# A decoder layer on eight cores: the order of rounding, statistics and weight splits in its head attention

## The chip, the cores and the metric

The kernel runs on 8 cores of one Trainium2 chip, as one program with the same code on each core and no exchange between them. Each core takes 2 of the 16 sequences. The time is that of the slowest core, in microseconds on the device; a profile shows one execution on the slowest of its cores, here core 3. The engines are TensorE (PE, with its weight loads PEld), VectorE (DVE), ScalarE (ACT), GpSimd (POOL) and SyncE (SP). Each runs its own queue of instructions in the order written, and they wait for each other with semaphores.

## The reference, cut to what matters

Three blocks follow one another, each with a residual and a layer norm behind it; the middle one is the block of this change.

```python
x = _layernorm(x + attn(x, ...))                 # rotary attention, heads of 8
x = _layernorm(x + xattn(x, ctx_2048, ...))      # the block of this change
x = _layernorm(x + ffn(x, ...))                  # experts

# xattn, 8 groups of 2 query heads of 128
ln_out = _ln(hidden_states, ln_w, ln_b)
q  = _ln(_fp8_linear_pertensor(ln_out, wq,  ...), qln_w,  qln_b)    # by head
k  = _ln(_fp8_linear_pertensor(ln_out, wk,  ...), kln_w,  kln_b)
v  = _fp8_linear_pertensor(ln_out, wv, ...)
core = _gqa(q, k, v)                                 # softmax(q k / sqrt(d)) v
qx = _ln(_fp8_linear_pertensor(ln_out, wqx, ...), qxln_w, qxln_b)
kx, vx = jnp.split(jnp.einsum('bsi,oi->bso', cond, w_kv_x), 2, axis=-1)
kx = _ln(kx, kxln_w, kxln_b)
xout = _gqa(qx, kx, vx)
catq = _div_clamp_fp8(jnp.concatenate([core, xout], axis=-1), proj_smooth)
return jnp.einsum('bsi,oi->bso', catq, wproj) * (proj_in_scale * proj_w_scale)
```

## The kernel before

A core holds its 2 sequences of 128 tokens. Stage A is the rotary attention, stage L the norm and the rounding of the inputs of the second block, stage B the second block ("head attention"), stage C the experts. The change lies in stage B.

Stage B goes over 8 units: 4 pairs of groups times 2 sequences. Each unit has two halves, so there are 16, numbered H or h from 0. An even half is the attention of the tokens to themselves (q, k, v), an odd half that to the context (qx, kx, vx). A half has 4 query heads and 2 key heads, each of 128 columns. The work of one half, with the engine that does it:

- TensorE projects the queries into one bank (`project_q`, L1084 and L1085) and the keys and values into another (`project_kv`; for a context half L1102 to L1104, on weights that were split in a high and a low part).
- VectorE takes the statistics of the 6 heads (`moments`, L971) and aggregates them (L975).
- GpSimd makes of them the reciprocal roots and the biases (`roots`, L853 to L856).
- ScalarE norms the 6 heads with these (`norm_q`, L910 and L914).
- TensorE turns queries and keys (L1112, L1120), ScalarE copies them out with the affine of the norm (`keep_qk`, L924, L927), and TensorE makes the scores (L1130).
- VectorE takes the maxima (`maxima`, L987), ScalarE the exponentials with their sums (`exps`, L934), VectorE the reciprocals of the sums (`sums`, L992), and GpSimd multiplies the weights by these in two steps (`weights`, L863).
- TensorE turns the weights (`turn_p`, L1139), ScalarE copies them (`keep_p`, L940), TensorE weighs the values (`weigh`, L1146), and VectorE divides by the smoothing factors into a 16-bit tile (`scaled`, L997).

When both halves of a unit are there, VectorE rounds them together to 8-bit steps: `rounding_begins` is `fp8_magic` with its three passes over 1024 columns (L644, L645, L646), `rounding_adds` one pass (L1009), and `rounding_ends` the last one (L1012, which writes `catq`). TensorE multiplies this by the projection's weights (`out_product`, L1161), and VectorE adds the result to the residual (`add_out`, L1017).

The halves are pipelined by an order written out by hand: in the step of half H each engine's loop has pieces of half H and of its neighbours. On VectorE the step of an odd half H (from 5 on) is: maxima of H, the residual's sum of an earlier unit, `scaled` of H-1, `sums` of H, the statistics of half H+3, and the beginning of the rounding of unit (H-3)/2. The step of an even half is: maxima of H, `scaled` of H-1, the adding pass of the rounding, `sums` of H, the statistics of H+3, the last pass of the rounding. From half 13 on there are no statistics left.

On GpSimd the step of a half is: the two steps of the weights, then loads where they fall due (L821, L824, L1286), then the roots of half H+3, and in halves 0, 1, 2, 3, 6 and 7 a split (`split_low`, L844): the low part of a block of the context's key and value weights, that is the weights less their high part. ScalarE makes the high part (`split_high`, L903), at the end of its steps 1, 2, 5 and 6 for the last two pairs of groups, and ahead of stage B for the first two. SyncE waits for these splits before it loads the next block of those weights, and behind that load its queue has the gate's load and the first eight weight tiles of stage C.

Which low part falls into which half is written so:

```python
lows_at = {max(4 * gp - 6, 0) + c: (gp, c) for gp in range(1, PAIRS) for c in range(KC)}
highs_at = {4 * gp - 7 + c: (gp, c) for gp in range(2, PAIRS) for c in range(KC)}
```

Of the kernel before, what the change touches and what calls it, by code (L numbers as in the profile page):

```python
# [628 lines left out]
XG, XH, XD = 8, 2, 128  # L629
# [153 lines left out]
def stage_b(nc, a, sem, sb, banks, xres, ident, e, a_done):  # L783
# [39 lines left out]
    def load_wp(pool, gp):  # L823
        pool.dma_start(wp[gp % 2][:], a["wproj_pairs"][gp]).then_inc(wp_loaded[gp % 2], 16)  # L824
# [21 lines left out]
    def gpsimd(pool, load_more):  # L846
        link = Chain(pool, b_pool, 1).link

        def roots(h):

            s = h % 2
            pool.wait_ge(var_ready, h + 1)
            pool.tensor_scalar(nmean[:, s], mv[:, s, :, 0], -1.0, None, ALU.mult)  # L853
            link(pool.tensor_scalar(nvar[:, s], mv[:, s, :, 1], EPS, None, ALU.add))
            link(pool.tensor_tensor(nrstd[:, s], nvar[:, s], e.minus_half[:], ALU.pow))  # L855
            pool.tensor_tensor(nbias[:, s], nmean[:, s], nrstd[:, s], ALU.mult).then_inc(rstd_ready, 1)  # L856

        def weights(h):
            s = h % 2
            pool.wait_ge(recip_ready, h + 1)  # L860
            for g in range(2):
                own = slice(g * XH, (g + 1) * XH)
                pool.tensor_tensor(probs[:, s, own], probs[:, s, own], ap_bcast(precip[:, s, own], 2, P), ALU.mult).then_inc(p_ready, 1)  # L863

        pool.wait_ge(b_pool, 1)
        roots(0)
        roots(1)
        for H in range(HALVES):
            if H == 1:
                roots(3)  # L870
            weights(H)
            if H == 0:
                roots(2)
            if H == 4:
                load_more(pool)
            if H in loads_w8_at:
                gp = loads_w8_at[H]
                pool.wait_ge(f_ready, 2 * 2 * NB * (gp - 1))
                load_w8(pool, gp)
            if H in loads_wp_at:  # L880
                gp = loads_wp_at[H]
                pool.wait_ge(y_ready, NB * (gp - 1))
                load_wp(pool, gp)
            if H >= 1 and H + 3 < HALVES:
                roots(H + 3)
            if H in lows_at:
                split_low(pool, *lows_at[H])

    def split_pair(act, gp):
        for c in range(KC):  # L890
# [71 lines left out]
                split_high(act, *highs_at[H])  # L962

    def moments(dve, h):
        s = h % 2
        dve.wait_ge(f_ready, 2 * h + 1)
        for i in range(HEADS):
            if i == PH:
                dve.wait_ge(f_ready, 2 * h + 2)
            src = bank_q[s][:, i * XD:(i + 1) * XD] if i < PH else bank_kv[s][:, (i - PH) * XD:(i - PH + 1) * XD]  # L970
            ins = dve.bn_stats(st[:, s, i, :], src)  # L971
        ins.then_inc(st_done, 1)
        dve.wait_ge(st_done, h + 1)
        for i in range(HEADS):
            ins = dve.bn_aggr(mv[:, s, i, :], st[:, s, i, :])  # L975
        ins.then_inc(var_ready, 1)
# [4 lines left out]
    def vector(dve, meanwhile, then, at_end):  # L981
        link = Chain(dve, b_dve).link

        def maxima(h):
            s = h % 2
            dve.wait_ge(s_ready, h + 1)
            dve.tensor_reduce(negmax[:, s], bank_s[s][:].rearrange("p (h k) -> p h k", h=PH), AX_X, ALU.max,  # L987
                              negate=True).then_inc(max_ready, 1)

        def sums(h):  # L990
            dve.wait_ge(exp_done, h + 1)
            dve.reciprocal(precip[:, h % 2], psum_[:, h % 2]).then_inc(recip_ready, 1)  # L992

        def scaled(h):
            s, gp = h % 2, pair(h)
            dve.wait_ge(o_ready, h + 1)
            dve.tensor_tensor(yb[h // 2 % 2][:, s], bank_s[s][:].rearrange("p (h t) -> p h t", h=PH),  # L997
                              ap_bcast(e.smooth_r[:, s, gp * PH:(gp + 1) * PH], 2, P), ALU.mult).then_inc(o_used, 1)

        def flat(t, s):  # L1000

            return (t[:] if s is None else t[:, s:s + 1]).rearrange("p s h t -> p (s h t)")

        def rounding_begins(U, s=None):
            dve.wait_ge(o_used, 2 * U + (1 if s == 0 else 2))
            fp8_magic(dve, link, flat(yb[U % 2], s), flat(magic, s))

        def rounding_adds(U, s=None):
            link(dve.tensor_tensor(flat(total, s), flat(yb[U % 2], s), flat(magic, s), ALU.add))  # L1009

        def rounding_ends(U, s=None):
            dve.tensor_tensor(flat(catq, s), flat(total, s), flat(magic, s), ALU.subtract).then_inc(cat_ready, 1)  # L1012

        def add_out(U):
            dve.wait_ge(y_ready, U + 1)
            x = xres[:, U % NB, :]
            dve.scalar_tensor_tensor(out=x, in0=T_KO[:, 0:D], scalar=e.out_scale[:, 0:1],  # L1017
                                     in1=x, op0=ALU.mult, op1=ALU.add).then_inc(y_used, 1)

        meanwhile(dve)  # L1020
        moments(dve, 1)
        for H in range(HALVES - 2):
            rounds, adds = (H - 3) // 2, (H - 5) // 2
            if H == 0:
                maxima(0)
                then(dve)
            if H >= 1:
                maxima(H)
            if H == 1:
                moments(dve, 3)  # L1030
            if H % 2 == 1 and adds >= 0:
                add_out(adds)
            if H >= 1:
                scaled(H - 1)
            if H % 2 == 0 and rounds >= 0:
                rounding_adds(rounds)
            sums(H)
            if H == 0:
                moments(dve, 2)
            if H >= 1 and H + 3 < HALVES:  # L1040
                moments(dve, H + 3)
            if H % 2 == 0 and rounds >= 0:
                rounding_ends(rounds)
            if H % 2 == 1 and rounds >= 0:
                rounding_begins(rounds)

        maxima(HALVES - 2)
        scaled(HALVES - 3)
        rounding_adds(UNITS - 3)
        sums(HALVES - 2)  # L1050
        rounding_ends(UNITS - 3)
        rounding_begins(UNITS - 2)
        add_out(UNITS - 3)
        rounding_adds(UNITS - 2)
        rounding_ends(UNITS - 2)
        maxima(HALVES - 1)
        scaled(HALVES - 2)
        sums(HALVES - 1)
        add_out(UNITS - 2)
        at_end(dve, 0)  # L1060
        rounding_begins(UNITS - 1, 0)
        at_end(dve, 1)
        rounding_adds(UNITS - 1, 0)
        rounding_ends(UNITS - 1, 0)
        scaled(HALVES - 1)
        rounding_begins(UNITS - 1, 1)
        rounding_adds(UNITS - 1, 1)
        rounding_ends(UNITS - 1, 1)
        at_end(dve, 2)
        add_out(UNITS - 1)  # L1070
# [585 lines left out]
```

## Time and profile before

| | |
|---|---|
| median of 3 runs | 287.66 us (287.44 to 304.35) |
| profiled execution | 287.68 us |
| span of its slowest core | 285.9 us |
| spans of all cores | 283.8 to 285.9 us |
| busy PE, DVE, ACT, POOL | 244.8, 186.3, 189.8, 166.3 us |

The median and the profiled execution are device times of the whole program; the span goes from the first to the last instruction of the slowest core, so 1.8 us lie around it. Busy times are over the whole span and mix stages with different limits: the experts of stage C keep TensorE full, the head attention doesn't. The highest of the three runs was disturbed.

### The profile page before, as it was taken

Reading aid. Unit: us, or ns where it says so; the run is one execution under the profiler, and the core shown is the slowest. Engines: PE = TensorE matmul, PEld = TensorE weight load, DVE = VectorE, ACT = ScalarE, POOL = GpSimd, SP = SyncE. Lnnn points to the kernel's source line nnn. Section 1 sums busy time; section 2 is a strip of 40 time slices with the busy share of each in tenths; the row PEclk is TensorE's granted clock in tenths of the full one; section 3 lists DMA queues with packets and bytes.
Section 4 is the critical chain, followed back from the end, with each engine's and each line's share of the span. In section 5 each row is a group of like instructions: output and inputs, shape, how many; then the busy total and the mean of one; then the engine's idle time right before and its main releaser. Section 6 shows DMA issues by size and latency. Waiting matters only on the chain.

```text
span 285.9 us, 5086 instructions; the slowest of 8 cores (283.8 to 285.9 us)
## 1 busy us (share of the span) xinstructions
PE 244.8 (86%) x1628; PEld 210.6 (74%) x1628; DVE 186.3 (65%) x558; ACT 189.8 (66%) x537; POOL 166.3 (58%) x202
## 2 busy tenths in 40 slices
PE   2879988879798898989998564989898999999992
PEld 1457655677577777868786443789898999999991
DVE  0677785888575677687877688375545655555554
ACT  1188985239899899989889855245655655666620
POOL 3076001541857885885767323756676988888722
PEclk9986999979999999999999998599999999999997
DMA  4540900292003999714003101272554565661001
GB/s 113 123 145 29 252 17 0 76 237 58 0 5 94 238 320 350 259 70 73 2 0 53 21 3 56 59 196 80 172 159 119 176 201 172 169 171 48 2 0 37
DMA packets 11147, 31.13 MB, mean 109 GB/s; under 512 B 2545, under 2 KB 4338, under 8 KB 10482
## 3 DMA queue, kind: packets, MB, share of 16 engines
q1 hardware_dynamic: 9280, 19.53, 23.9%
q0 software_dynamic: 1296, 11.01, 14.3%
q10 hardware_dynamic: 546, 0.27, 0.4%
q8 instruction: 13, 0.21, 0.3%
q14 instruction: 12, 0.10, 0.1%
HBM read 32.65 MB, written 0.26 MB: 115 GB/s over the span
## 4 chain that ended last, share of the span: by engine, by line
PE 47%; DVE 20%; ACT 19%; POOL 7%; issue 5%; DMA 1%; POOLq 0%; ACTq 0%; DVEq 0%
PE bank L1515 5%; PE bank L1517 5%; PE bank L1516 5%; ACT sb_probs L269 3%; ACT sb_normed L910 3%; PE bank L1532 3%; PE bank L1146 3%; PE bank L1534 3%; PE bank L1533 3%; POOL sb_b_nrstd L855 2%; ACT sb_b_probs L934 2%; DVE sb_b_catq L1012 2%; PE bank L1084 2%; PE bank L1085 2%; PE bank L1524 2%
## 5 line engine op out<-in xcount | busy, mean ns | idle before, releaser
L1305 POOL TENSOR_TENSOR sb_e_wl<-sb_e_raw,sb_e_wh 128x768 fp32r<-128x768 f32 x40 | 74.3, 1864 | 21.2 <-ACT sb_e_wh L1325 20.1
L1515 PE MATMUL bank<-sb_x_h,sb_e_wh 128*128 128x256 f32 x160 | 45.5, 284 | 0.0
L1516 PE MATMUL bank<-sb_x_h,sb_e_wl 128*128 128x256 f32 x160 | 45.2, 283 | 0.0
L1517 PE MATMUL bank<-sb_x_l,sb_e_wh 128*128 128x256 f32 x160 | 45.2, 282 | 0.0
L1365 ACT ACTIVATE sb_e_hid_h<-bank 128x256 fp32r<-128x256 f32 x40 | 15.4, 385 | 36.5 <-DVE bank L1456 35.0
L1325 ACT ACTIVATE sb_e_wh<-sb_e_raw 128x768 fp32r<-128x768 f32 x40 | 33.3, 844 | 0.0
L1515 PEld LDWEIGHTS bank<-sb_x_h,sb_e_wh 128*128 128x128 f32 x160 | 30.8, 192 | 0.0
L1516 PEld LDWEIGHTS bank<-sb_x_h,sb_e_wl 128*128 128x128 f32 x160 | 30.6, 192 | 0.0
L1517 PEld LDWEIGHTS bank<-sb_x_l,sb_e_wh 128*128 128x128 f32 x160 | 30.6, 191 | 0.0
L1458 DVE TENSOR_TENSOR sb_e_hid_l<-bank,sb_e_hid_h 128x256 fp32r<-128x256 f32 x40 | 17.0, 425 | 19.5 <-ACT sb_e_hid_h L1365 19.5
L863 POOL TENSOR_TENSOR sb_b_probs<-sb_b_probs,sb_b_precip 128x256 f32<-128x256 f32 x32 | 19.8, 638 | 16.4 <-DVE sb_b_precip L992 16.4
L934 ACT ACTIVATE sb_b_probs<-bank,sb_b_negmax 128x128 f32<-128x128 f32 x64 | 23.1, 396 | 7.7 <-DVE sb_b_negmax L987 7.7
L971 DVE BATCH_NORM_STATS2 sb_b_st<-bank 128x6 f32<-128x128 f32 x96 | 21.7, 285 | 8.8 <-PE bank L1085 5.6
L910 ACT ACTIVATE sb_normed<-bank,sb_b_nbias,sb_b_nrstd 128x128 f32<-128x128 f32 x64 | 24.2, 475 | 1.0 <-POOL sb_b_nbias L856 0.9
L1456 DVE TENSOR_TENSOR bank<-sb_e_gated,bank 128x256 f32<-128x256 f32 x40 | 17.1, 428 | 11.9 <-PE bank L1524 11.9
L1084 PE MATMUL bank<-sb_w,sb_xq_h 128*128 128x512 f32 (+1 forms) x64 | 22.2, 363 | 3.1 <-DVE sb_xq_l L770 3.1
L168 POOL TENSOR_SCALAR sb_ln_veps<-sb_ln_mv 128x1 f32<-128x1 f32 x8 | 1.9, 232 | 39.4 <-DVE sb_ln_mv L173 39.4
L1532 PE MATMUL bank<-sb_e_wh,sb_e_hid_h 128*128 128x256 f32 x80 | 22.8, 285 | 0.8 <-DVE sb_e_hid_l L1458 0.8
L855 POOL TENSOR_TENSOR sb_b_nrstd<-sb_b_nvar,sb_b_minus_half 128x6 f32<-128x6 f32 x16 | 22.4, 1399 | 1.3
L1534 PE MATMUL bank<-sb_e_wh,sb_e_hid_l 128*128 128x256 f32 x80 | 22.7, 283 | 0.0
L1406 DVE TENSOR_TENSOR sb_e_gated<-sb_e_sg,bank 128x256 f32<-128x256 f32 x40 | 16.8, 421 | 8.8 <-ACT sb_e_sg L1352 4.7
L1533 PE MATMUL bank<-sb_e_wl,sb_e_hid_h 128*128 128x256 f32 x80 | 22.6, 282 | 0.0
(198 smaller groups left out, 682.1 us busy)
## 6 DMA issues: line engine op xcount, KB each, us to landing
sb_e_raw<-w_tiles SPq DMA_DIRECT2D x40, 384.0 KB, 3.6
sb_w<-w_pairs POOLq DMA_DIRECT2D x4, 1536.0 KB, 10.0
sb_sel<-sel POOLq DMA_DIRECT2D x1, 2560.0 KB, 15.3
sb_wc_raw<-wc_pairs SPq DMA_DIRECT2D x4, 512.0 KB, 5.4
sb_wp<-wproj_pairs POOLq DMA_DIRECT2D x4, 512.0 KB, 9.0
sb_xT<-xT SPq DMA_DIRECT2D x1, 256.0 KB, 4.1
sb_w_o<-w_oT SPq DMA_DIRECT2D x1, 256.0 KB, 3.8
sb_xres<-x SPq DMA_DIRECT2D x1, 256.0 KB, 4.7
```

Source lines behind the costliest of these rows:

```text
L855: link(pool.tensor_tensor(nrstd[:, s], nvar[:, s], e.minus_half[:], ALU.pow))
L910: ins = act.activation(normed[:, s, i, :], bank_q[s][:, i * XD:(i + 1) * XD], ACT.Identity, bias=nbias[:, s, i:i + 1], scale=nrstd[:, s, i ...
L934: ins = act.activation(probs[:, s, i, :], bank_s[s][:, i * P:(i + 1) * P], ACT.Exp, bias=negmax[:, s, i:i + 1], accum_out=psum_[:, s, i:i ...
L1084: pe.matmul(out, e.x_h[:, b, kind, c, :], w8[gp % 2][:, c, cols], start=(c == 0), stop=False)
L1305: pool.tensor_tensor(w_l[k][:], e.raw[t % RAWS][:], w_h[k][:].bitcast(F32), ALU.subtract).then_inc(w_ready, 1)
L1325: act.activation(w_h[k][:], e.raw[t % RAWS][:], ACT.Copy).then_inc(w_high, 1)
L1515: pe.matmul(bank[:, 0:NT], w_h[k][:, col], e.x_h[:, c, :], start=(c == 0), stop=False)
L1516: pe.matmul(bank[:, 0:NT], w_l[k][:, col], e.x_h[:, c, :], start=False, stop=False)
L1517: mm = pe.matmul(bank[:, 0:NT], w_h[k][:, col], e.x_l[:, c, :], start=False, stop=(c == KC - 1))
L1532: pe.matmul(out, hid_h[p][:, own(b)], wd_h, start=False, stop=False)
L1533: pe.matmul(out, hid_h[p][:, own(b)], wd_l, start=False, stop=False)
L1534: mm = pe.matmul(out, hid_l[p][:, own(b)], wd_h, start=False, stop=(t == TILES - 1))
```

## The change

Three orders change, all in stage B; no instruction is added or taken away, and each computes what it did.

On VectorE, in odd halves from 3 on, the beginning of the rounding (three passes) goes ahead of the statistics of half H+3. In even halves from 4 on the last pass of the rounding goes between the statistics of the four query heads and those of the two key heads. For this `moments` is cut in two: `query_stats` takes the four query heads once the queries are projected, `key_moments` the two key heads once the keys are, and aggregates all six. In halves 1 and 2, where there is nothing to round, the order stays what it was.

On GpSimd the split of the context weights' low part goes ahead of the roots of the same step.

```diff
@@ gpsimd
-            if H >= 1 and H + 3 < HALVES:
-                roots(H + 3)
             if H in lows_at:
                 split_low(pool, *lows_at[H])
+            if H >= 1 and H + 3 < HALVES:
+                roots(H + 3)
@@ statistics
     def moments(dve, h):
+        query_stats(dve, h)
+        key_moments(dve, h)
+
+    def query_stats(dve, h):
         s = h % 2
         dve.wait_ge(f_ready, 2 * h + 1)
-        for i in range(HEADS):
-            if i == PH:
-                dve.wait_ge(f_ready, 2 * h + 2)
-            src = bank_q[s][:, i * XD:(i + 1) * XD] if i < PH else bank_kv[s][:, (i - PH) * XD:(i - PH + 1) * XD]
-            ins = dve.bn_stats(st[:, s, i, :], src)
+        for i in range(PH):
+            dve.bn_stats(st[:, s, i, :], bank_q[s][:, i * XD:(i + 1) * XD])
+
+    def key_moments(dve, h):
+        s = h % 2
+        dve.wait_ge(f_ready, 2 * h + 2)
+        for i in range(PH, HEADS):
+            ins = dve.bn_stats(st[:, s, i, :], bank_kv[s][:, (i - PH) * XD:(i - PH + 1) * XD])
         ins.then_inc(st_done, 1)
         dve.wait_ge(st_done, h + 1)
         for i in range(HEADS):
@@ vector
+            if H % 2 == 1 and rounds >= 0:
+                rounding_begins(rounds)
             if H >= 1 and H + 3 < HALVES:
-                moments(dve, H + 3)
+                query_stats(dve, H + 3)
             if H % 2 == 0 and rounds >= 0:
                 rounding_ends(rounds)
-            if H % 2 == 1 and rounds >= 0:
-                rounding_begins(rounds)
+            if H >= 1 and H + 3 < HALVES:
+                key_moments(dve, H + 3)
```

## Rows read from the trace of the kernel before

**Rows 1.** Busy time by engine in one pair of halves: us, busy us (instructions), clock, DMA.

```profile
140.70:152.80 12.10, 11.47 (x76) 9.74 (x75) 9.43 (x37) 10.98 (x37) 7.96 (x13) 1.00 0.00 1
```

**Rows 2.** Waits, halves 3 to 13: who for whom, us in total, times, longest.

```profile
ACT sb_b_probs L934 <- DVE sb_b_negmax L987: 5.3, 7, 1.1
```

**Rows 3.** Timeline of VectorE, halves 11 and 12: start, us, instructions [idle before, releaser].

```profile
144.49 0.17 DVE L992 RECIPROCAL sb_b_precip<-sb_b_psum 128x4 f32<-128x4 f32 x1
145.47 1.45 DVE L971 BATCH_NORM_STATS2 sb_b_st<-bank 128x6 f32<-128x128 f32 x6 [0.82 <-PE bank L1085]
...
147.39 0.39 DVE L644 TENSOR_SCALAR sb_b_y<-sb_b_y 128x1024 bf16<-128x1024 bf16 x1
...
148.74 0.69 DVE L987 TENSOR_REDUCE sb_b_negmax<-bank 128x4 f32<-128x512 f32 x1
...
151.07 0.18 DVE L992 RECIPROCAL sb_b_precip<-sb_b_psum 128x4 f32<-128x4 f32 x1 [0.42 <-ACT sb_b_probs L934]
...
152.36 0.50 DVE L971 BATCH_NORM_STATS2 sb_b_st<-bank 128x6 f32<-128x128 f32 x2 [0.33 <-PE bank L1104]
...
153.32 0.66 DVE L1012 TENSOR_TENSOR sb_b_catq<-sb_b_total,sb_b_magic 128x1024 bf16<-128x1024 bf16 x1
153.94 0.69 DVE L987 TENSOR_REDUCE sb_b_negmax<-bank 128x4 f32<-128x512 f32 x1
```

**Rows 4.** Timeline of ScalarE: exponentials of half 12, what follows, exponentials of 13.

```profile
149.46 0.37 ACT L934 ACTIVATE sb_b_probs<-bank,sb_b_negmax 128x128 f32<-128x128 f32 x1 [1.05 <-DVE sb_b_negmax L987]
...
150.85 0.80 ACT L924 ACTIVATE sb_qTb<-bank,sb_norm_b,sb_norm_w 128x512 f32<-128x512 f32 x1
...
154.76 0.46 ACT L934 ACTIVATE sb_b_probs<-bank,sb_b_negmax 128x128 f32<-128x128 f32 x1
...
156.42 0.78 ACT L924 ACTIVATE sb_qTb<-bank,sb_norm_b,sb_norm_w 128x512 f32<-128x512 f32 x1
```

**Rows 5.** Timeline of TensorE's weight loads, end of half 12 and start of 13.

```profile
152.57 0.20 PEld L1139 LDWEIGHTS bank<-sb_ident,sb_b_probs 128*128 128x128 f32 x2 [0.27 <-POOL sb_b_probs L863]
...
154.03 0.55 PEld L1161 LDWEIGHTS bank<-sb_wp,sb_b_catq 128*128 128x128 bf16 x6 [0.32 <-DVE sb_b_catq L1012]
```

**Rows 6.** Timeline of VectorE: the reciprocals of halves 3, 5, 7 and 9.

```profile
95.04 0.17 DVE L992 RECIPROCAL sb_b_precip<-sb_b_psum 128x4 f32<-128x4 f32 x1
...
107.43 0.17 DVE L992 RECIPROCAL sb_b_precip<-sb_b_psum 128x4 f32<-128x4 f32 x1
...
120.01 0.17 DVE L992 RECIPROCAL sb_b_precip<-sb_b_psum 128x4 f32<-128x4 f32 x1
...
132.39 0.17 DVE L992 RECIPROCAL sb_b_precip<-sb_b_psum 128x4 f32<-128x4 f32 x1
```

**Rows 7.** Timeline of VectorE in half 13: reciprocal and three rounding passes.

```profile
156.59 0.17 DVE L992 RECIPROCAL sb_b_precip<-sb_b_psum 128x4 f32<-128x4 f32 x1
156.67 0.40 DVE L644 TENSOR_SCALAR sb_b_y<-sb_b_y 128x1024 bf16<-128x1024 bf16 x1
157.10 0.72 DVE L645 TENSOR_SCALAR sb_b_magic<-sb_b_y 128x1024 uint16<-128x1024 uint16 x1
157.85 0.72 DVE L646 TENSOR_SCALAR sb_b_magic<-sb_b_magic 128x1024 bf16<-128x1024 bf16 x1
```

**Rows 8.** Timeline of GpSimd: roots in half 11, weights of 12 and 13.

```profile
147.56 0.33 POOL L853 TENSOR_SCALAR sb_b_nmean<-sb_b_mv 128x6 f32<-128x6 f32 x1 [1.64 <-DVE sb_b_mv L975]
...
149.99 0.72 POOL L856 TENSOR_TENSOR sb_b_nbias<-sb_b_nmean,sb_b_nrstd 128x6 f32<-128x6 f32 x1
151.33 1.18 POOL L863 TENSOR_TENSOR sb_b_probs<-sb_b_probs,sb_b_precip 128x256 f32<-128x256 f32 x2 [0.62 <-DVE sb_b_precip L992]
...
156.84 1.45 POOL L863 TENSOR_TENSOR sb_b_probs<-sb_b_probs,sb_b_precip 128x256 f32<-128x256 f32 x2 [0.74 <-DVE sb_b_precip L992]
```

**Rows 9.** All last rounding passes: ns min/median/max, first and last start.

```profile
L1012 DVE TENSOR_TENSOR sb_b_catq<-sb_b_total,sb_b_magic x9: 424/659/1946, 103.9 to 176.8; 128x1024 bf16<-128x1024 bf16 x7, 128x512 bf16<-128x512 bf16 x2
```

**Rows 10.** Timeline of GpSimd in half 3: the split behind the roots.

```profile
101.22 1.29 POOL L844 TENSOR_TENSOR sb_wc_l<-sb_wc_raw,sb_wc_h 128x512 fp32r<-128x512 f32 x1
```

More of the change, by code:

```diff
@@ L883, in gpsimd @@
                 load_wp(pool, gp)
+            if H in lows_at:
+                split_low(pool, *lows_at[H])
             if H >= 1 and H + 3 < HALVES:
                 roots(H + 3)
-            if H in lows_at:
-                split_low(pool, *lows_at[H])
     def split_pair(act, gp):
```

## The prediction

> **What bounds the kernel now.** S(H) below is the start of the reciprocal of half H, the moment at which VectorE has the sums of that half's exponentials; the halves run from 0 to 15, and the two moved orders act in halves 3 to 12. I read the busy time of each engine over one steady pair of halves first: in 12.10 us no engine is full, ScalarE is nearest with 10.98, PE has 11.47 of modelled matmul time, and the TensorE clock is granted in full, at the upper of its two levels [rows 1]. So this stage is a ring of waits, and an order can be worth something. The list of waits says where to look: from half 3 to 13 ScalarE, the fullest, idles for 5.3 us in 7 places for the maxima of VectorE [rows 2]. The timelines then give the ring. In odd half 11 VectorE takes the reciprocal at 144.49, idles 0.82 us for the query projection, takes six statistics, aggregates, makes three rounding passes from 147.39, and only at 148.74 comes to the maxima of half 12 [rows 3]; ScalarE has waited 1.05 us for them when it begins the exponentials at 149.46 [rows 4]. In even half 12 the last rounding pass stands behind the key statistics, which wait for the key projection (0.33), and TensorE, which has waited 0.27 for GpSimd's weights, waits 0.32 for that pass [rows 3, 5].
>
> **How long a pair is.** S(3), S(5), S(7), S(9) are 95.04, 107.43, 120.01, 132.39 [rows 6], S(11) is 144.49 [rows 3], S(13) is 156.59 [rows 7]: the pairs last 12.39, 12.58, 12.38, 12.10 and 12.10, together 61.55 us. A pair without extras is built so: from S(11) to the maxima 4.25, from there to the exponentials 0.72, from there to S(12) at 151.07 another 1.61, and from S(12) to S(13) 5.52 [rows 3, 4, 7].
>
> **Odd halves: rounding first.** The three passes take 1.35 from start to start where they stand now (147.39 to 148.74) [rows 3]. Moved, they begin right behind the reciprocal, in the 0.82 us of waiting, and that is the very place where half 13 has them already, as it has no statistics. There GpSimd multiplies the weights at the same time, and both are slower: the passes end 1.98 after S(13) (157.85 + 0.72 - 156.59) [rows 7] and the two weight steps take 1.45 instead of the 1.18 of half 12 [rows 8]. So between 1.43 after S (nothing lost) and 1.35 + 1.18 + 0.08 = 2.61 (each one waits out the other) I take 1.98, the row of the same meeting. By then both projections are there, so the six statistics and the aggregation run through in 1.92 (145.47 to 147.39) [rows 3]; with 0.05 between, the maxima begin at S + 3.95 instead of 4.25. They gain 0.30, not the 0.82 of the gap.
>
> The Trainium skill ("SBUF — State Buffer", Who interferes with whom) says that VectorE in a two-port mode and GpSimd hold one pair of ports by turns, each for a whole instruction, and that the other blocks fully. The slowing of both engines in half 13 agrees in kind [rows 7, 8]; taken at its word it would give the 2.61, which is the second rival below.
>
> The statistics end 1.0 later after S (3.90 instead of 2.90), and the roots of half H+3 on GpSimd with them. Before, the roots ended 3.2 after the statistics (149.99 + 0.72 against some 147.5), the last of their steps stretched to 0.72 [rows 8]. Queued behind them are the weights of the next half, which will be wanted 0.26 after its reciprocal, at S + 6.54. The roots have 2.6 us to do so. I take it that they make it, because the passes that now run beside their start have gone; the third rival has the other case. Behind the statistics the maxima are queued, and only ScalarE waits for them.
>
> **Even halves: the last pass between the statistics.** S(12) is at S(11) + 3.95 + 0.72 + 1.61 = 6.28 (6.58 before). The four query statistics take some 0.24 each, so the last pass can begin at S + 1.07. The weights run until S + 1.45 (151.33 + 1.18 against 151.07) [rows 8]; as the pass and the weights both read their operands in SBUF, I let the pass wait for their end and count its full 0.62 (153.32 to 153.94) [rows 3]: it ends at S + 2.07. Its bounds are nothing, since VectorE would idle 0.33 there anyway, and 1.95, the longest that one such pass took [rows 9]; I stand near the low end, as the median of the nine is 0.66. Key statistics and aggregation take 0.96 (152.36 to 153.32), so the next maxima begin at S + 3.03 instead of 2.87, and the exponentials at S + 3.75. ScalarE's own work would let them begin at 3.69 (154.76 - 151.07) [rows 4], so 0.06 is lost here. Against that TensorE loses its 0.32 of waiting for the pass and most of the 0.27 for the weights [rows 5], so the turned queries of the next half come ahead of ScalarE (before, ScalarE got to them at 156.42, 1.66 after the exponentials' start and not 1.39 as from 149.46 to 150.85 [rows 4]), and the reciprocal follows 1.61 after the exponentials as in the even half, not 1.83.
>
> **Sum of a pair.** 6.28 + 3.75 + 1.61 = 11.64 instead of 12.10: 0.46 less.
>
> **GpSimd: split ahead of the roots.** Nothing is added; in halves 1, 2, 3, 6 and 7 a step of 1.29 us [rows 10] goes ahead of the roots. It waits for a high part that ScalarE made a half or more earlier, so its new place adds no wait. In halves 3 and 7 it stood between roots and weights, and the pairs 3 to 5 and 7 to 9 are 0.28 longer than those at the end; moved, it fills GpSimd's idle time ahead of the statistics, and I take these 0.28 off twice. In halves 1, 2 and 6 the roots start later instead, by at most its 1.29, but they are wanted by ScalarE two halves on, and the next weights wait for a reciprocal: nothing. In half 1 the split also lets SyncE's queue go on, to one 512 KB load, the gate's load and the first eight 384 KB tiles, earlier by the roots that it no longer stands behind; a steady pair moves nothing by DMA (share 0.00) [rows 1], so I count nothing. No DMA of GpSimd's own queue is passed. One cost is open: in halves 3 and 7 the split now follows the weights directly, and the third rounding pass may meet it. Between nothing and 1.29 in each; I take nothing, as the pass is issued before the weights end.
>
> **The sum.** The pair 5 to 7 is 0.48 longer than a plain one (ScalarE's two high splits lie in it), and keeps that: 12.12. The others become 11.64: 4 x 11.64 + 12.12 = 58.68 instead of 61.55, so 2.87 less. Nothing behind half 13 is touched, and the last stage starts as much earlier. The profiled execution took 287.68 with a span of 285.9, as good as the median of 287.66: 287.68 - 2.87 = **284.8 us**.
>
> **Rivals.** (1) *TensorE takes over* (284.2). If the passes meet nothing, the maxima come 0.55 sooner still, but TensorE's own ring is only shorter by its two waits: 12.10 - 0.27 - 0.32 = 11.51 per pair, 4 x 11.51 + 12.0 = 58.0. For it: the passes' three starts are early. Against it: half 13. (2) *Whole instructions exclude each other* (288.0): the passes end at 2.61, the maxima come at S + 4.58, 0.33 later than before, and a pair is 4.58 + 0.72 + 1.61 + 3.75 + 1.61 = 12.27: 0.17 more, five times, less the 0.56 of the split's new place. For it: that the two engines slow each other is seen [rows 7, 8]. Against it: half 13 shows 1.98. (3) *The roots hold the weights* (287.1): at their old 3.2 us they end at S + 7.1, the weights begin 0.26 later than now (S + 6.84), the transposes and the next scores too, and this uses up what TensorE gained; again only the split's 0.56 is left. It decides from 2.6 us on. (4) *Slower: the last pass is stuck in front of the key statistics* (289.6). In its old place a late pass held only TensorE; now the key statistics, the next maxima and ScalarE are behind it. At 1.95 [rows 9] it ends at S + 3.02, the maxima come at 3.98, the exponentials at 4.70, and a pair is 6.28 + 4.70 + 1.61 = 12.59: 0.49 more, five times, less 0.56. It decides from the point where the pass ends at S + 2.53, 0.46 later than I have it. For it: the weights run at just that time; against it: they end 0.4 after the pass is ready. That the order doesn't change at all is no case, as each engine works through its queue in order.
>
> **How the numbers follow.** Forecast 0.48, rivals in turn 0.10, 0.14, 0.10 and 0.10; 0.08 for what none of them names. The forecast, (1), (2) and (3) hold 0.82, so the range goes from 283.6 (0.6 under rival 1, for waits that I rounded) to 288.1 (just above rivals 2 and 3; the two halves with a split in the way of the third pass, at 2.6 in all, end inside). 2% of the time before is 5.75 us, about what a measurement of this kernel can tell from no change; every named case lies inside. Even ScalarE without its 1.05 of waiting would give 5 x 1.05 + 0.56 = 5.8. So faster 0.02, within 0.95, slower 0.03.
>
> **What would show it.** In an odd half: passes from S on lasting about 1.9 us, no idle time ahead of the statistics, ScalarE's wait for the maxima down from 1.05 to some 0.75, weights of some 1.45. In an even half: the last pass ahead of the two key statistics, no wait of TensorE for it, the weights following their reciprocal. In halves 3 and 7 the split directly behind the weights. Pairs of 11.6 us. The forecast is wrong if the weights wait for roots, if the last pass is over 1 us long, or if pairs shrink by over 0.6.

## The result, and the profile after

The changed kernel took 284.82 us as a median of 4 runs (284.39 to 285.15), the kernel before 287.74 beside it: a ratio of 0.9899, with an interval of 0.9882 to 0.9917. The profiled execution took 285.15 us with a span of 283.4, on core 5. All numbers below are from its trace, where not said otherwise.

The busy time of each engine over one pair, S(11) to S(13), in the columns of [rows 1]:

```profile
142.15:153.71 11.56, 11.08 (x75) 9.57 (x73) 10.18 (x38) 11.03 (x37) 7.35 (x13) 1.00 0.22 33
```

The same work as in [rows 1] takes 11.56 us instead of 12.10. The waits from half 3 to 13 (who for whom, us in total, times, longest), to be held against [rows 2]:

```profile
PEld bank L1155 <- ACT sb_b_pT L940: 4.1, 6, 1.2
...
POOL sb_b_probs L863 <- DVE sb_b_precip L999: 2.4, 8, 0.6
ACT sb_b_probs L934 <- DVE sb_b_negmax L994: 2.3, 4, 0.7
```

ScalarE's waiting for maxima has gone from 5.3 us in 7 places to 2.3 in 4. TensorE's waits for GpSimd and for the last pass [rows 5] are not in this list any more; what is left is its wait for the turned weights. The timeline of VectorE in halves 11 and 12 answers to [rows 3]:

```profile
142.15 0.17 DVE L999 RECIPROCAL sb_b_precip<-sb_b_psum 128x4 f32<-128x4 f32 x1
142.23 0.40 DVE L644 TENSOR_SCALAR sb_b_y<-sb_b_y 128x1024 bf16<-128x1024 bf16 x1
142.66 0.72 DVE L645 TENSOR_SCALAR sb_b_magic<-sb_b_y 128x1024 uint16<-128x1024 uint16 x1
143.42 0.72 DVE L646 TENSOR_SCALAR sb_b_magic<-sb_b_magic 128x1024 bf16<-128x1024 bf16 x1
144.17 0.89 DVE L972 BATCH_NORM_STATS2 sb_b_st<-bank 128x6 f32<-128x128 f32 x4
...
145.49 0.51 DVE L982 BATCH_NORM_AGGREGATE sb_b_mv<-sb_b_st 128x2 f32<-128x6 f32 x6
145.92 0.66 DVE L994 TENSOR_REDUCE sb_b_negmax<-bank 128x4 f32<-128x512 f32 x1
147.03 0.69 DVE L1004 TENSOR_TENSOR sb_b_y<-bank,sb_smooth_r 128x512 bf16<-128x512 f32 x1 [0.45 <-PE bank L1155]
147.63 0.68 DVE L1016 TENSOR_TENSOR sb_b_total<-sb_b_y,sb_b_magic 128x1024 bf16<-128x1024 bf16 x1
148.35 0.18 DVE L999 RECIPROCAL sb_b_precip<-sb_b_psum 128x4 f32<-128x4 f32 x1
...
149.43 0.92 DVE L1019 TENSOR_TENSOR sb_b_catq<-sb_b_total,sb_b_magic 128x1024 bf16<-128x1024 bf16 x1
150.26 0.48 DVE L978 BATCH_NORM_STATS2 sb_b_st<-bank 128x6 f32<-128x128 f32 x2
...
151.36 0.69 DVE L994 TENSOR_REDUCE sb_b_negmax<-bank 128x4 f32<-128x512 f32 x1
...
153.71 0.17 DVE L999 RECIPROCAL sb_b_precip<-sb_b_psum 128x4 f32<-128x4 f32 x1
```

The passes stand where VectorE had idled, with no idle time up to the maxima. ScalarE, the exponentials of halves 12 and 13 and what follows the latter, against [rows 4]:

```profile
146.61 0.37 ACT L934 ACTIVATE sb_b_probs<-bank,sb_b_negmax 128x128 f32<-128x128 f32 x1 [0.53 <-DVE sb_b_negmax L994]
...
152.08 0.37 ACT L934 ACTIVATE sb_b_probs<-bank,sb_b_negmax 128x128 f32<-128x128 f32 x1
...
153.53 0.78 ACT L924 ACTIVATE sb_qTb<-bank,sb_norm_b,sb_norm_w 128x512 f32<-128x512 f32 x1
```

GpSimd, weights of half 11, first and last step of the roots behind them, weights of half 12, against [rows 8]:

```profile
142.39 1.46 POOL L863 TENSOR_TENSOR sb_b_probs<-sb_b_probs,sb_b_precip 128x256 f32<-128x256 f32 x2 [0.28 <-DVE sb_b_precip L999]
146.09 0.26 POOL L853 TENSOR_SCALAR sb_b_nmean<-sb_b_mv 128x6 f32<-128x6 f32 x1 [2.24 <-DVE sb_b_mv L982]
...
148.17 0.21 POOL L856 TENSOR_TENSOR sb_b_nbias<-sb_b_nmean,sb_b_nrstd 128x6 f32<-128x6 f32 x1
148.61 1.19 POOL L863 TENSOR_TENSOR sb_b_probs<-sb_b_probs,sb_b_precip 128x256 f32<-128x256 f32 x2 [0.23 <-DVE sb_b_precip L999]
```

Step by step, in us (S is the reciprocal's start of the half):

| step | before | forecast | after |
|---|---|---|---|
| odd half: three passes end, after S | | 1.98 | 1.99 |
| six statistics and aggregation | 1.92 | 1.92 | 1.75 |
| maxima begin, after S | 4.25 | 3.95 | 3.77 |
| ScalarE's wait for them | 1.05 | 0.75 | 0.53 |
| S(12) less S(11) | 6.58 | 6.28 | 6.20 |
| roots end, after the statistics (in the after trace 146.00 to 148.38) | 3.2 | at most 2.6 | 2.38 |
| even half: key statistics begin behind the last pass, after S | | 2.07 | 1.91 |
| maxima of 13 begin, after S(12) | 2.87 | 3.03 | 3.01 |
| S(13) less S(12) | 5.52 | 5.36 | 5.36 |
| pair | 12.10 | 11.64 | 11.56 |
| S(3) to S(13) | 61.55 | 58.68 | 58.38 |

The pairs are 11.54, 12.05, 11.68, 11.55 and 11.56, so the stage lost 3.17. Of that the profiled span shows 2.5 (285.9 to 283.4): S(3) came 0.29 later on this core, and the stretch behind S(13) was 0.38 longer.

### The profile page after: what moved, and what is told of

Same layout as the page of the kernel before. It is cut to its first block, busy times and chain, and to the rows that moved or that the text cites. A ratio compares the mean times of both kernels' runs of the same rounds, so it can differ in the third digit from the quotient of the medians.

```text
span 283.4 us, 5086 instructions; the slowest of 8 cores (280.4 to 283.4 us)
## 1 busy us (share of the span) xinstructions
PE 244.5 (86%) x1628; PEld 211.2 (75%) x1628; DVE 190.5 (67%) x558; ACT 189.7 (67%) x537; POOL 164.3 (58%) x202
## 4 chain that ended last, share of the span: by engine, by line
PE 42%; ACT 27%; DVE 19%; issue 5%; POOL 3%; DMA 1%; POOLq 0%; ACTq 0%; DVEq 0%
PE bank L1524 6%; PE bank L1526 6%; PE bank L1525 6%; ACT sb_b_probs L934 5%; ACT sb_normed L910 4%; ACT sb_probs L269 4%; PE bank L1541 3%; PE bank L1543 3%; PE bank L1542 3%; PE bank L1155 2%; ACT sb_normed L914 2%; ACT sb_qTb L924 2%; PE bank L1533 2%; DVE bank L1465 2%; ACT sb_pT_h L276 1%
## 5 line engine op out<-in xcount | busy, mean ns | idle before, releaser
L863 POOL TENSOR_TENSOR sb_b_probs<-sb_b_probs,sb_b_precip 128x256 f32<-128x256 f32 x32 | 21.0, 677 | 13.9 <-DVE sb_b_precip L999 13.7
L1093 PE MATMUL bank<-sb_w,sb_xq_h 128*128 128x512 f32 (+1 forms) x64 | 23.0, 373 | 3.2 <-DVE sb_xq_l L770 3.2
L1155 PE MATMUL bank<-sb_b_pT,sb_vv 128*128 128x256 f32 x64 | 18.6, 415 | 5.6 <-ACT sb_b_pT L940 5.6
L855 POOL TENSOR_TENSOR sb_b_nrstd<-sb_b_nvar,sb_b_minus_half 128x6 f32<-128x6 f32 x16 | 21.7, 1356 | 1.3
```

Source lines behind the costliest of these rows:

```text
L1093: pe.matmul(out, e.x_h[:, b, kind, c, :], w8[gp % 2][:, c, cols], start=(c == 0), stop=False)
L1155: mm = pe.matmul(bank_s[s][:, g * XH * P:(g + 1) * XH * P], vv[h % 3][:, g, :], pT[:, s, g * XH:(g + 1) * XH, :].rearrange("p h t -> p (h ...
```

## Experiments

**Each part alone, and each pair of parts.** Six kernels, each with one or two of the three orders as changed and the rest as before.

The odd order alone:

```diff
             if H % 2 == 1 and rounds >= 0:
                 rounding_begins(rounds)
             if H >= 1 and H + 3 < HALVES:
                 query_stats(dve, H + 3)
-            if H % 2 == 0 and rounds >= 0:
-                rounding_ends(rounds)
             if H >= 1 and H + 3 < HALVES:
                 key_moments(dve, H + 3)
+            if H % 2 == 0 and rounds >= 0:
+                rounding_ends(rounds)
...
-            if H in lows_at:
-                split_low(pool, *lows_at[H])
             if H >= 1 and H + 3 < HALVES:
                 roots(H + 3)
+            if H in lows_at:
+                split_low(pool, *lows_at[H])
```

> Only the odd halves' order (rounding ahead of the statistics); the last pass and the splits stand as before. Two theories. Two rings: the pair is set by the longer of two rings of waits, one over VectorE's maxima and ScalarE's exponentials, one over TensorE (turned weights, scores, last pass, output product, weighing, turning). TensorE still waits for the last pass behind the key statistics, so pairs stay at some 12.1 us although ScalarE's wait for the maxima falls to about 0.6: 287.5 us, at most 0.4 under before. Additive: each part brings what its own wait showed; 0.38 in each of five pairs: 285.9 us.

The even order alone puts `rounding_begins` behind `key_moments` and the split behind the roots:

> Only the even halves' order (last pass between the query and the key statistics). Two rings: TensorE's 0.32 of waiting for the pass goes, the ring over the maxima, with the rounding still ahead of them, holds a plain pair at 11.9, and the two pairs with a split behind the roots do not move: 287.1 us. Additive: 0.16 in each of five pairs, 287.0 us; the two do not differ here, the run gives the share.

GpSimd's order alone, in the kernel before:

> Only GpSimd's order (split ahead of the roots). Both theories: the pairs from half 3 to 5 and 7 to 9 lose the 0.28 us by which they are longer than plain ones, 12.39 and 12.38 become 12.1: 287.1 us. If the split was no cost, 287.7.

Both orders of VectorE, the split behind the roots:

> Both orders of VectorE without GpSimd's. Two rings: the roots now start 0.9 us later after the reciprocal, so a split behind them holds the weights of halves 4 and 8 by about a microsecond; these two pairs stay near 12.3 while the other three have 11.55 to 12.05: 286.3 us, so the split's new place is worth 1.5 in company and 0.6 alone. Additive: 0.56 less gain than with it, 285.4 us.

The odd order and GpSimd's, the last pass behind the key statistics:

> The odd order and GpSimd's order as changed, the even halves' order as in the kernel before (query and key statistics ahead of the last round pass). Theory (the edits don't add: each moved step meets a GpSimd step unless all are moved): TensorE still waits for the last pass, which stands behind the key heads' statistics, so plain pairs stay at the 12.1 us of the odd order alone; the split of half 6, now directly behind the weights, meets the last pass in its old place, so half 6 takes about 6.5 us where the kernel before has 5.9; the three passes of half 3 no longer wait behind a split. The sum is near 61.5 us from reciprocal to reciprocal over ten halves, and the time 287.3 to 288.2. Rival, that the edits add: the odd order alone cost 1.4 us and GpSimd's order alone 0.1, so 289.1 to 289.3.

The even order and GpSimd's, the three passes behind the statistics:

> Even halves' order and GpSimd's order, odd halves as before. Two rings and one port: with the split out of the last pass's way the even order costs nothing any more in halves 4 and 8, and with the last pass earlier the split of half 6 meets no pass; pairs of some 12.0, the one with the high splits 12.1: 286.2 us. Additive from the single runs (even 0.7 slower, split the same): 288.4 us.

| changed | ratio to before | interval | S(3) to S(13) |
|---|---|---|---|
| none | 1 | | 61.55 |
| odd | 1.0053 | 1.0037 to 1.0069 | 62.82 |
| even | 1.0020 | 1.0008 to 1.0033 | 62.35 |
| split | 1.0003 | 0.9993 to 1.0012 | 61.59 |
| odd, even | 1.0076 | 1.0053 to 1.0100 | 62.55 |
| odd, split | 1.0009 | 0.9996 to 1.0022 | 61.61 |
| even, split | 0.9975 | 0.9960 to 0.9990 | 60.57 |
| all three | 0.9899 | 0.9882 to 0.9917 | 58.38 |

(Each stretch is read on the slowest core of a kernel's profiled execution; the odd order's on core 3, as its slowest core, 6, comes at the end of this document.) No part alone makes the kernel faster, and with two of three the best gain is a quarter of the whole. The parts don't add. Neither theory of the first four runs had passes of VectorE that meet a split in it, and they missed: the odd order alone took 289.08 us, 1.6 above the higher figure, the even one 288.42, 1.3 above, both together 290.26, 4.0 above. The two expectations written with these meetings in view did better: 287.44 for odd and split is inside the range, 286.94 for even and split lies between the theory (286.2) and the sum of the parts (288.4). The traces say where each part is lost. With the odd order alone, on core 6, GpSimd behind its roots and VectorE in half 3:

```profile
93.34 1.28 POOL L844 TENSOR_TENSOR sb_wc_l<-sb_wc_raw,sb_wc_h 128x512 fp32r<-128x512 f32 x1
```

```profile
93.76 1.15 DVE L644 TENSOR_SCALAR sb_b_y<-sb_b_y 128x1024 bf16<-128x1024 bf16 x1
```

The first pass, 0.40 elsewhere, runs into the split of half 2, which in its old place lies just there, and is done 0.29 behind it. In a plain pair of the same kernel (6.20 and 5.90) TensorE's weight loads still wait for the last pass behind the key statistics:

```profile
144.15 0.77 PEld L1170 LDWEIGHTS bank<-sb_wp,sb_b_catq 128*128 128x128 bf16 x8 [0.57 <-DVE sb_b_catq L1019]
```

With the odd order and GpSimd's this wait is 0.57 too, and the pair 12.1. With the even order alone the last pass meets the split of half 3 and the weights that it holds up (GpSimd, then VectorE):

```profile
100.74 1.29 POOL L844 TENSOR_TENSOR sb_wc_l<-sb_wc_raw,sb_wc_h 128x512 fp32r<-128x512 f32 x1
101.99 1.64 POOL L863 TENSOR_TENSOR sb_b_probs<-sb_b_probs,sb_b_precip 128x256 f32<-128x256 f32 x2
```

```profile
102.01 1.15 DVE L1019 TENSOR_TENSOR sb_b_catq<-sb_b_total,sb_b_magic 128x1024 bf16<-128x1024 bf16 x1
```

Half 4 takes 6.26 there, 5.81 before. With GpSimd's order alone the halves 4 and 8 are shorter (5.52 and 5.48, before 5.81 and 5.82), but half 6 takes 6.52 instead of 5.87, as its split, now behind the weights and the issue of a load, meets the last pass in its old place, so that 0.63 won and 0.65 lost come out as 287.74 us, the figure expected for a split that costs nothing:

```profile
115.00 1.28 POOL L844 TENSOR_TENSOR sb_wc_l<-sb_wc_raw,sb_wc_h 128x512 fp32r<-128x512 f32 x1
```

```profile
115.53 1.31 DVE L1012 TENSOR_TENSOR sb_b_catq<-sb_b_total,sb_b_magic 128x1024 bf16<-128x1024 bf16 x1
```

Beside both orders of VectorE the split's new place is worth 4.2 us of the stage (62.55 to 58.38): in its old place the pairs from 3 and 7 take 13.6 and 13.9. (That is from a profiled execution of 288.34 us, 1.9 under the median of this kernel; the last section comes back to it.) That the even order cuts TensorE's wait and the odd one ScalarE's is seen in the kernels with two; a pair is 12.0 to 12.1 as long as either wait is left.

**Are the passes slow because of the weights?** In odd halves the passes stand between the two groups of statistics, when the weights are over.

```diff
-            if H % 2 == 1 and rounds >= 0:
-                rounding_begins(rounds)
             if H >= 1 and H + 3 < HALVES:
                 query_stats(dve, H + 3)
+            if H % 2 == 1 and rounds >= 0:
+                rounding_begins(rounds)
```

> The changed kernel, but in odd halves the three round passes stand between the query heads' and the key heads' statistics, so the weights on GpSimd (1.45 us) are over when the passes begin. Theory (the passes are slowed only by the weights beside them): they take 1.35 to 1.5 us together and not 1.99, the statistics keep their length, and the maxima begin at the same point or up to 0.5 us earlier, less what the query statistics now lose beside the weights; the pair, set by TensorE, stays at 11.5 to 11.6, and the time within 0.5 us of the changed kernel, 284.4 to 285.3. Rival A (the passes are slow because three follow each other and not because of GpSimd): they stay at 1.9 to 2.0. Rival B (TensorE waits for the passes of the odd half as well, as it waited for the last pass): the products on the context wait by 0.5 us or more in odd halves, the pair is 11.9 to 12.1 and the time 286.3 to 287.3.

287.30 us, a ratio of 0.9999 (0.9989 to 1.0010). The passes did what the theory says, the time did not: it is 2 us above its range, at the upper end of rival B's, but not for rival B's reason, as TensorE's longest wait for the turned weights in the pair is 0.66, against 0.68 in the changed kernel. VectorE in half 11, and ScalarE's exponentials of half 12:

```profile
144.62 0.89 DVE L972 BATCH_NORM_STATS2 sb_b_st<-bank 128x6 f32<-128x128 f32 x4 [0.81 <-PE bank L1094]
145.43 0.41 DVE L644 TENSOR_SCALAR sb_b_y<-sb_b_y 128x1024 bf16<-128x1024 bf16 x1
145.87 0.43 DVE L645 TENSOR_SCALAR sb_b_magic<-sb_b_y 128x1024 uint16<-128x1024 uint16 x1
146.33 0.43 DVE L646 TENSOR_SCALAR sb_b_magic<-sb_b_magic 128x1024 bf16<-128x1024 bf16 x1
146.80 0.50 DVE L978 BATCH_NORM_STATS2 sb_b_st<-bank 128x6 f32<-128x128 f32 x2
...
147.75 0.66 DVE L994 TENSOR_REDUCE sb_b_negmax<-bank 128x4 f32<-128x512 f32 x1
```

```profile
148.45 0.37 ACT L934 ACTIVATE sb_b_probs<-bank,sb_b_negmax 128x128 f32<-128x128 f32 x1 [0.89 <-DVE sb_b_negmax L994]
```

The passes take 1.37 from start to start, so beside the weights it is GpSimd that makes two of them 0.72 long. And yet the slow place is the better one: here the 0.81 of idling is back, the maxima begin at S + 4.11 instead of 3.77, ScalarE waits 0.89 for them instead of 0.53, and a pair is 11.84. The rows point to the ring over the maxima as what sets it here; no run tests that. The larger loss is elsewhere: in halves 3 and 7 the first pass runs into the split again (it is 1.16 long in half 3; these halves take 7.16, and 6.20 and 6.24 in the changed kernel), which is 1.9 of the 2.9 us by which the stage is longer.

**What sets the pair now?** The maxima of odd rounds made earlier, by the first of the three passes, the clamp, put ahead of `scaled`, where VectorE waits anyway:

```diff
+            if H % 2 == 1 and rounds >= 0:
+                rounding_clamps(rounds)
             if H >= 1:
                 scaled(H - 1)
...
             if H % 2 == 1 and rounds >= 0:
-                rounding_begins(rounds)
+                rounding_steps(rounds)
```

> The changed kernel with the first of the three rounding passes (the clamp) taken ahead of the odd half's scaled(H-1), into 0.4 us in which VectorE waits for TensorE. The way from the odd reciprocal to the maxima falls from 3.77 to about 3.4 us. Two rings: TensorE's ring (11.55 in a pair without a pause of TensorE) holds the pair; at most 0.05 a pair, 284.6 us, and ScalarE's 0.53 of waiting for the maxima goes to some 0.2 without a gain. Rival, the maxima's ring binds: 0.35 in each of five pairs, 283.1 us.

0.9888 (0.9861 to 0.9915), a median of 283.94: not to be told from the changed kernel. The maxima of half 12 came at S + 3.19 (140.55 to 143.74), 0.58 earlier, and the pair was 6.12 + 5.42 = 11.54. So the ring over the maxima does not set it. VectorE, then TensorE's weight loads:

```profile
143.74 0.69 DVE L994 TENSOR_REDUCE sb_b_negmax<-bank 128x4 f32<-128x512 f32 x1
```

```profile
144.18 0.73 PEld L1167 LDWEIGHTS bank<-sb_b_pT,sb_vv 128*128 128x128 f32 x4 [0.67 <-ACT sb_b_pT L940]
```

The product on the context then waits as long as in the changed kernel (0.67, and 0.68 there), and that wait lies in the ring that sets the pair. In the changed kernel TensorE's rows are

```profile
145.86 1.13 PE L1155 MATMUL bank<-sb_b_pT,sb_vv 128*128 128x256 f32 x4 [0.48 <-ACT sb_b_pT L940]
...
152.90 0.60 PE L1121 MATMUL bank<-sb_ident,sb_normed 128*128 128x128 f32 x4
...
157.42 0.92 PE L1155 MATMUL bank<-sb_b_pT,sb_vv 128*128 128x256 f32 x3 [0.63 <-ACT sb_b_pT L940]
```

TensorE works without a gap from the weighing of half 11 at 145.86, through a whole half, to the turned queries of the next (till 153.50). ScalarE starts on these at 153.53 and goes without a gap through copies, norms and the turned weights, for which the next weighing waits until 157.42: 7.67 + 3.89 = 11.56, which is the pair.

The output product moved to the other half, as cover for TensorE's wait there:

```diff
-            if H % 2 == 1 and H >= 5:
-                out_product((H - 5) // 2)
+            if H % 2 == 0 and H >= 6:
+                out_product((H - 6) // 2)
```

> The changed kernel with the output product of a unit moved half a step on: from behind the scores of an odd half to behind those of the next even half, where TensorE waits some 0.5 us for ScalarE's copy; the sum into the residual and the wait on it move with it. Takes 0.87 us out of TensorE's ring and puts about 0.4 back. Two rings: TensorE's ring falls to about 11.1, the maxima's ring of 11.46 binds now: 0.1 a pair, 284.4 us. Rival, TensorE's ring alone sets the pair: 0.45 a pair, 282.8 us.

0.9902 (0.9879 to 0.9926), pair 6.26 + 5.27: the same, as the wait went into the odd half's step (0.70 at 150.85). Neither of the two expectations for the pair, 0.1 and 0.45 less, came. Both moves together:

> Both edits of the two runs beside it. Two rings: only together do they pay, both rings fall to about 11.1 to 11.2 and ScalarE, busy for 11.0 of a pair, becomes the limit: 0.35 to 0.4 a pair, 283.0 us. Additive: the sum of the two single gains.

0.9933 (0.9908 to 0.9958), a median of 285.64 where 283.0 was expected. The time is above the changed kernel's, though the intervals just overlap, and the pair is 11.5: half 13, behind the pairs, takes 6.36 on six cores and 7.94 on one, instead of 6.2 (last section). The same with the adding pass put ahead of `scaled` in even halves:

> The changed kernel with three steps moved: the clamp ahead of the scaled pass in odd halves, the output product put behind the next half's scores, and in even halves the adding pass ahead of the scaled pass. Theory (TensorE's own work of two halves sets the pair, 11.5 us): the reciprocals of even halves come 0.3 to 0.6 us earlier, the last pass follows the weights and is not longer than 0.8 us, and the pair still takes 11.3 to 11.55 us; the time is 284.0 to 285.3. Rival (VectorE's order still sets it): each pair is shorter by 0.3 us or more, the pair 11.0 to 11.2 and the time 282.3 to 283.3.

0.9941 (0.9925 to 0.9958), 285.58 us and 0.3 above its range; the plain pair is 11.50 again, against the rival. The stage is 0.7 longer than in the changed kernel, through the pair from half 5, which takes 13.1 instead of 12.05: in half 6 the last pass stands beside the issue of a load on GpSimd (112.67 to 113.32) and the split behind it (113.35 to 114.64).

```profile
113.00 2.19 DVE L1029 TENSOR_TENSOR sb_b_catq<-sb_b_total,sb_b_magic 128x1024 bf16<-128x1024 bf16 x1
```

**The ring cut where it is.** The clamp and the adding pass ahead of `scaled`, the output product where the change has it, and half of the next query projection issued into TensorE's wait:

```diff
+            early = H % 2 == 0 and H >= 4 and H + 3 < HALVES
+            if early:
+                project_q(H + 3, range(1))
             if H >= 1:
                 weigh(H - 1)
...
             if H >= 1 and H + 3 < HALVES:
-                project_q(H + 3)
+                project_q(H + 3, range(early, KC))
```

> The changed kernel with three moves and no work added or taken away: the clamp ahead of the scaled pass in odd halves; the adding pass ahead of the scaled pass in even halves; and on TensorE, in even halves, the first half of the next query projection (two products of 0.24 us) issued before the product on the context, where TensorE waits 0.68 us for the turned probabilities in the changed kernel. Theory (two halves are TensorE's own work of 10.9 us plus this wait): the wait falls to about 0.2 us, the pair from 11.55 to 10.95 to 11.2 us, five pairs give 1.8 to 3.0 us, and the time is 281.3 to 282.8. Rival A (ScalarE's round of copies and exponentials, or the ring over the maxima, at 11.46 us, is as long as TensorE's): the pair stays at 11.4 to 11.55 and the time at 283.5 to 285.0. Rival B (each order that puts more VectorE passes beside the weights loses them again): 285 or more, with the last pass 1.1 us long.

0.9825 (0.9798 to 0.9853), a median of 282.98 against 287.69 (0.2 above the range expected), the profiled execution 281.56. It is faster than both kernels; its interval lies below that of the change. The pair is 5.48 + 5.59 = 11.07. Engines over the pair, and TensorE's weight loads:

```profile
138.76:149.83 11.07, 11.00 (x74) 9.37 (x72) 9.83 (x38) 11.00 (x37) 7.81 (x13) 1.00 0.17 21
```

```profile
142.39 0.73 PEld L1169 LDWEIGHTS bank<-sb_b_pT,sb_vv 128*128 128x128 f32 x4 [0.44 <-ACT sb_b_pT L940]
```

From this weighing at 142.39 to ScalarE's next copy at 149.59 it is 7.20 instead of 7.67, by the two products that went ahead. ScalarE is busy for 11.00 of 11.07 and has no gap of over 0.1 in this pair, so it is now the bound itself; TensorE's wait, expected at 0.2, stays at 0.44. The half projection was not run by itself: what is shown is that the two moves of VectorE with the moved output product left the pair at 11.50, and with the half projection in its stead it is 11.07.

## Why the prediction was right, and where its steps were not

The time, 284.8 forecast and 284.82 measured, came out by the terms that the table shows; that it did so to 0.02 us is luck. The stage lost 3.17 and not 2.87, 0.07 to 0.10 more in four of five pairs, the profiled span only 2.5, and the four runs spread over 0.76. **The odd half** went as argued: the passes fill the 0.82 of waiting, last 1.99 and not 1.35, and the statistics behind them run through. Mis-sized was the term of the statistics, 1.75 and not 1.92. The row of 1.92 counted six together [rows 3], and held a wait of some 0.17 that its group doesn't show: in the kernel before, TensorE's key projection ended at 146.39, while the four query statistics, begun at 145.47 and 0.81 long from start to start (144.17 to 144.98 in the trace after), were over at 146.28.

```profile
146.11 0.28 PE L1085 MATMUL bank<-sb_w,sb_xq_l 128*128 128x256 f32 x1
```

Behind the passes the statistics no longer wait for a projection. The Trainium skill's rule ("SBUF — State Buffer", Who interferes with whom) made rival 2, with 2.61. Its kind is borne out where one long step of GpSimd stands before one pass: the pass beside the split is 1.15 long and ends 0.29 behind it. The sum of all steps is not: two steps of weights and three passes, alternating, took 1.99 together, not 2.61.

**The even half** was within 0.02 at the maxima, by two misses that cancel. The last pass didn't wait for the end of the weights: it began beside them at S + 1.08 and was 0.92 long where the forecast counted 0.62, and the key statistics began behind it at S + 1.91, 0.16 earlier than forecast. From there to the maxima it was 1.10 and not 0.96, as TensorE's scores ended only at 151.32 (maxima at 151.36). Rival 4, the last pass stuck in front of the key statistics, didn't come; its 1.95 was taken from a pass of half the width in another stretch. Rival 3 was nearest to deciding: the roots ended 2.38 behind the statistics, and the weights began 0.23 later, held by nothing but their reciprocal.

**What sets the pair** was wrong. The forecast let the ring over the maxima set it, with the reciprocal 1.61 behind the exponentials in the odd half as before. It came 1.74 behind them (146.61 to 148.35), as `scaled` waited 0.45 for TensorE's weighing and the adding pass for that. The pair belongs to TensorE and ScalarE; this is rival 1's ring, with its price (11.51) and not its condition: the passes did meet GpSimd. Forecast and rival lay 0.13 apart, so the time couldn't tell them apart; the clamp's experiment did.

**GpSimd's order** was right in sign only in company. "These 0.28 off twice" is what it does alone in halves 4 and 8 (0.29 and 0.34), and "in halves 1, 2 and 6 nothing" is wrong twice: alone it loses 0.65 in half 6, and beside the odd order its old place in half 2 makes half 3 0.6 longer. The terms were priced one by one, each against the kernel before, and added. With all three moved the sum holds, since each meeting that one part makes another part takes away; for the two orders of VectorE without the split's the terms give 5 x 0.46 = 2.3 us less, and the stage got 1.0 longer.

The open cost of the split behind the weights was nothing, as taken: in half 3 it starts at 96.99, 0.39 behind the start of the third pass, which is 0.72 long as in other halves:

```profile
96.99 1.45 POOL L844 TENSOR_TENSOR sb_wc_l<-sb_wc_raw,sb_wc_h 128x512 fp32r<-128x512 f32 x1
```

## What to carry to other kernels

Price a reordering as a whole: a step that is moved makes room in one place and a meeting in another, and here each of three moves alone was worth nothing or less, and all three 1%. When a wait goes, work out the length of every other ring from the same rows, with its waits, before naming the new bound: two rings 0.1 us apart give the same time and ask for different next moves. A slower pass in a gap (1.99 us in 0.82 of idling) can beat a fast one behind it.

## Not expected of the hardware

Behind some of TensorE's long waits the granted clock fell, on single cores. In the kernel with both moves (output product and clamp) core 0 in half 13, TensorE's weight loads, and then the clock (the seventh column behind the stretch is TensorE's):

```profile
152.94 0.20 PEld L1161 LDWEIGHTS bank<-sb_ident,sb_b_probs 128*128 128x128 f32 x2 [1.97 <-ACT sb_qTb L924]
153.64 0.29 PEld L1161 LDWEIGHTS bank<-sb_ident,sb_b_probs 128*128 128x128 f32 x2 [0.49 <-POOL sb_b_probs L863]
153.91 1.83 PEld L1152 LDWEIGHTS bank<-sb_kTb,sb_qTb 128*128 128x128 f32 x8
```

```profile
154.00:158.00 4.00, 4.00 (x22) 3.53 (x21) 1.18 (x2) 2.79 (x12) 0.00 (x0) 0.63 0.00 0
```

and core 3, with waits nearly as long (on core 1 they were 1.96 and 0.49, and its clock stayed at 1.00 too):

```profile
152.75 0.20 PEld L1161 LDWEIGHTS bank<-sb_ident,sb_b_probs 128*128 128x128 f32 x2 [1.83 <-ACT sb_qTb L924]
153.45 0.20 PEld L1161 LDWEIGHTS bank<-sb_ident,sb_b_probs 128*128 128x128 f32 x2 [0.49 <-POOL sb_b_probs L863]
153.61 0.97 PEld L1152 LDWEIGHTS bank<-sb_kTb,sb_qTb 128*128 128x128 f32 x8
```

```profile
154.00:158.00 4.00, 3.17 (x25) 2.69 (x24) 2.58 (x6) 4.00 (x15) 0.00 (x0) 1.00 0.00 0
```

On core 0 the scores took 1.83 us instead of 0.97, with a granted clock of 0.50 from 154 to 156, the lower of its two levels (1.2 and 2.4 GHz), and half 13 took 7.94 instead of 6.24. In the kernel with three moves three of eight cores did the same (7.85 to 7.87 instead of 6.2), and in the one with the odd order alone core 6, behind waits of 1.53 and 0.88 in half 4 (8.57 instead of 6.32; clock 0.74 from 103 to 107). In the changed kernel and in the last one the wait at this place is 1.29 and 1.36, and no core's half 13 is over 6.2. So on those cores half 13 lost some 1.6 us where these orders had won 0.06 in a pair (11.56 to 11.50), and since the slowest core counts, one in eight can be enough. In the profiled execution with both moves it was not: core 7, without the fall, ended as late as core 0 (282.8 and 282.7). In the five others the slowest core had a mean clock of 0.942 to 0.947, against 0.949 to 0.961 in the changed kernel. With both orders of VectorE and the split in its old place the same is to be suspected: in at least five of its twelve executions one core or two, at mean clocks of 0.950 to 0.956, lie 2.7 to 3.7 us above the middle of the eight, and this kernel's time grew by 2.2 us while the profiled stage grew by 1.0. No trace of those executions shows it. What decides between two cores with nearly the same wait, no run here shows.
